# First attention of an audio tower: three heads' value products ahead of score groups three to five and five behind, in place of four and four

**Trace summary.** One profiled execution on the slowest core, in us unless ns is written; L12 is line 12 of the kernel. 1 busy time (PEld: TensorE's weight loads), 2 busy tenths in 40 slices (PEclk: granted clock), 3 DMA queues, 4 the chain that ended last, 5 costly groups with the idle time before them and its releaser, 6 DMA issues. The chain is left out here.

```text
span 951.5 us, 18121 instructions
## 1 busy us (share of the span) xinstructions
PE 738.2 (78%) x5402; PEld 597.9 (63%) x5414; DVE 717.6 (75%) x2305; ACT 574.2 (60%) x1340; POOL 112.0 (12%) x99
## 2 busy tenths in 40 slices
PE   7988825677776888886745999999858898777786
PEld 5766624666765777775632676667635666546676
DVE  5788578899999999996355777777537889757774
ACT  2555457898999999998301655566514666433332
POOL 2112000000000000000000121111104555300000
PEclk8999965899999778887856999999978999889998
DMA  4305010000010000000000000000000000000001
GB/s 151 122 22 185 2 11 4 6 7 6 6 8 7 7 6 6 6 3 6 1 1 1 1 1 0 0 0 0 1 1 1 0 0 1 1 1 0 0 1 45
DMA packets 54328, 14.86 MB, mean 16 GB/s; under 512 B 51088, under 2 KB 53264, under 8 KB 53392
## 3 DMA queue, kind: packets, MB, share of 16 engines
q1 hardware_dynamic: 54288, 14.37, 6.2%
HBM read 6.89 MB, written 1.05 MB: 8 GB/s over the span
## 5 line engine op out<-in xcount | busy, mean ns | idle before, releaser
L717 PE MATMUL psum<-QK,Qd 128*128 (+12 forms) x512 | 101.3, 357 | 39.0 <-DVE top L874 36.9
L717 PEld LDWEIGHTS psum<-QK,Qd 128*128 128x128 f32 x512 | 93.9, 233 | 50.4 <-DVE top L874 33.9
L745 PE MATMUL psum<-PT,Vm 128*128 128x128 f32 (+1 forms) x512 | 95.5, 343 | 9.2 <-issue 7.1
L1220 POOL TENSOR_TENSOR Wn<-Wn,winv 128x1024 f32<-128x1024 f32 x16 | 30.4, 1901 | 539.4 <-DVE winv L1259 539.4
L786 ACT ACTIVATE Ex<-S,top 128x256 f32<-128x256 f32 (+15 forms) x256 | 80.3, 395 | 15.2 <-DVE top L874 15.1
L745 PEld LDWEIGHTS psum<-PT,Vm 128*128 128x128 f32 x512 | 79.1, 201 | 16.1 <-issue 10.1
L796 ACT ACTIVATE Ex<-Ex,scale 128x256 f32<-128x256 f32 (+15 forms) x256 | 78.1, 398 | 11.3 <-DVE Ex L893 11.3
L874 DVE CUSTOM_DVE_ANT_0 S<-psum,causal 128x256 f32<-128x256 f32 (+15 forms) x256 | 61.4, 296 | 26.6 <-PE psum L717 17.0
L883 DVE TENSOR_TENSOR_SCAN Ex<-tables_sb,Ex 128x2176 f32<-128x2176 f32 x16 | 75.0, 4685 | 5.0 <-ACT Ex L786 5.0
L729 PE MATMUL psum<-W,S 128*128 128x128 f32 x384 | 60.7, 321 | 5.3 <-ACT PT L829 2.9
L729 PEld LDWEIGHTS psum<-W,S 128*128 128x128 f32 x384 | 55.8, 173 | 7.2 <-issue 3.1
(11 more groups left out here) (291 smaller groups left out, 1739.2 us busy)
## 6 DMA issues: line engine op xcount, KB each, us to landing
tables_sb<-tables SPq DMA_DIRECT2D x1, 2176.0 KB, 8.2
chunks<-x_chunks SPq DMA_DIRECT2D x16, 128.5 KB, 2.1
Qd<-S SPq DMA_DIRECT2D x2, 1024.0 KB, 4.9
Vm<-S SPq DMA_DIRECT2D x2, 1024.0 KB, 4.6
Qd<-QK SPq DMA_DIRECT2D x128, 8.0 KB
W<-weights SPq DMA_DIRECT2D x1, 1842.0 KB, 12.6
Vm<-V SPq DMA_DIRECT2D x32, 32.0 KB, 2.3
out<-h_all SPq DMA_DIRECT2D x1, 1024.0 KB, 3.9
```

The source lines that it names most:

```text
L717: last = t_.matmul(psum[:, (u * NB + n) % 2, at:at + SPAN[j]], Qd[:, u, j].rearrange("p h q -> p (h q)"), QK[:, bass.ds(b * ROWS, SPAN[j]) ...
L745: last = t_.matmul(psum[:, 6 + u, kb * P:ROWS], vm[kb], mine, start=(h == 0 and kb == 0), stop=(h == H - 1 and kb == 0), skip_group_check= ...
```

**Timings so far.**

| what | value |
|---|---|
| median of 3 runs | 953.0 us (952.85 to 955.46) |
| the profiled execution | 953.28 us, span 951.5 us |
| mean granted TensorE clock | 0.888 |
| TensorE matmul busy | 738.2 us (78%) |
| VectorE busy | 717.6 us (75%) |
| ScalarE busy | 574.2 us (60%) |
| first attention, about | 140 to 450 us of the span |

**Computes.**

```python
q, k, v = (proj(q_w, q_b), proj(k_w, k_b), proj(v_w, v_b))
scores = jnp.einsum('bhqd,bhkd->bhqk', q, k) / jnp.sqrt(jnp.float32(dk))
mask = jnp.tril(jnp.ones((s, s), bool))
p_ = jax.nn.softmax(jnp.where(mask, scores, -1e+32), axis=-1) * mask
distcum = jnp.cumsum(p_, axis=-1)
disttotal = p_.sum(-1, keepdims=True)
...
dist = jax.lax.stop_gradient(jnp.sqrt(jnp.clip((disttotal - distcum) * pos, 0.0)))
total_effect = jnp.clip(jnp.exp(dist * gamma), 1e-05, 100000.0)
scores = jnp.where(mask, scores * total_effect, -1e+32)
p = jax.nn.softmax(scores, axis=-1)
...
out = jnp.einsum('bhqk,bhkd->bhqd', p, v)
```

**Change tried.** The split of the heads between the two calls of `weighted_values` goes from 4 and 4 to 3 and 5. No instruction is added or taken away; the two products of the fourth head move behind the three score groups. The split has effect in turns 2 to 14, in which both kinds of work exist.

```diff
@@ -758,11 +758,11 @@
 
                     def step(b, u, there):
                         if there(-2):
-                            weighted_values(b - 2, u, range(0, H // 2))
+                            weighted_values(b - 2, u, range(0, 3))
                         if there(1):
                             scores(b + 1, 1 - u, range(2, NB))
                         if there(-2):
-                            weighted_values(b - 2, u, range(H // 2, H))
+                            weighted_values(b - 2, u, range(3, H))
                         if there(-1):
                             transposes(b - 1, 1 - u, (0, 1))
                         if there(-2):
```

**Outcome.** The edit hardly moved the run time (+0.34%).

| | before | after |
|---|---|---|
| median | 953.55 us (19 runs, 951.11 to 957.49) | 956.85 us (19 runs, 955.75 to 960.67) |
| ratio | | 1.0034, 95% interval 1.0024 to 1.0044 |
| the profiled execution, its span | 953.28 us, 951.5 us | 957.93 us, 956.1 us |

The change costs 3.3 us.

The account below looks back on a forecast made before the run. VectorE was taken to pace the steady first attention, busy 18.61 of 20 us. Over 13 turns, 0.3 us lost against up to 1.3 us won meant about no change: 953.2 us, range 950.0 to 957.0.

Parts of the forecast that it names:

- The steady turn: First attention, 13 turns of about 20.7 us: moving one head, 0.72 us, behind the score groups leaves 0.02 us lost a turn.
- ScalarE taking that back out of its other waits: Behind the score groups: the reciprocal starts 0.72 us later; waits of 0.44 and 0.26 us for row minima absorb 0.70 us.
- The rival that the lateness would enter each turn: ScalarE cannot use its waits: 0.72 us enters each of 13 turns, 9.4 us, giving 962 us; slower by over 0.3% had 0.20.
- the pause was counted as free: Ahead of the third score group: TensorE's idle time grows from 1.24 to about 1.96 us; at most 0.1 us a turn to win.
- a shift of a microsecond or two in later stages: TensorE's changed pauses may shift where its granted clock, 0.91, falls, and with it later stages by a microsecond or two.

**Why the time rose, and where the prediction was wrong.**

The main cause: moving a head behind the score groups lengthens TensorE's pause ahead of them from 1.2 to 1.9 us in a steady turn, and with the longer pause the granted clock is at its lower level, 1.2 GHz, in single turns just while TensorE computes the score groups and the heads behind them, which VectorE and ScalarE wait for. The change took 956.85 us against 953.55 us. With the pause brought back to 1.2 us by three spare products ahead of the first head, and five heads still behind the groups, the kernel took 953.62 us, a ratio of 1.0001 (0.9983 to 1.0019) to the kernel before, where the change has 1.0034 (1.0024 to 1.0044). The spare products shorten the pause and add activity at once; which of the two keeps the clock up was not separated.

- **The steady turn: right in its outcome.** The forecast had VectorE pacing the turn, its wait of 0.72 us for the third score group untouched, the wait of ScalarE's reciprocal of the softmax sums growing by 0.7 us, and ScalarE taking that back out of its other waits. In the trace after, VectorE's wait is 0.72 us, the reciprocal's 1.34 or 1.42 us instead of 0.69 or 0.77 us, and turns last 20.56 and 20.69 us as before. One detail was wrong: of ScalarE's two waits for row minima only that of 0.44 us went, that of 0.26 us stayed, and the rest came out of a gap of 0.24 us between two copies of the probabilities (2.16 us for the pair before, 1.92 us after). The rival that the lateness would enter each turn and give 962 us is refuted by these turns, and by the 953.62 us of the kernel with five heads behind and the short pause.
- **The step that failed: the pause was counted as free.** The prediction called TensorE's idle time ahead of the score groups harmless and let it grow to 1.96 us (1.88 us measured). The clock was mentioned only as a shift of a microsecond or two in later stages. It cost time in the attention itself: the granted clock from 381 to 391 us was 0.67 and then 0.65 where the kernel before had 1.00 and 0.98. The mean clock of the stage, 0.87 from 140 to 430 us against 0.85 before, does not show this, as the kernel before has its low stretches behind another pause, where VectorE does not wait for TensorE.
- **The term that was missing.** In such a turn the five-head product takes 5.6 instead of 3.5 us, so the reciprocal waits 3.6 instead of 1.4 us. ScalarE had 0.7 us to give, not 2.9. VectorE, which paces the turn, then waits 0.73 us for the fourth score group and 1.09 us for the decay effects. The one slow steady turn cost 1.98 us and turn 2, the first with all the work, about 1.2 us, 3.1 us together from the first scan to the last. The end of the stage gave 0.8 us back.
- **Turn 2 is not explained by the length of the pause.** There the clock fell in both kernels, after 3.0 us of pause before and 3.8 us after. Before, it was back by 176 us, ahead of the heads behind the groups; after, it stayed at 0.50 from 171 to 180.5 us. With one head left out behind the groups, in the turns that hold them, the pause was 3.65 us, and with three spare products ahead of the first head in all turns it was 3.78 us; yet in both the clock was back ahead of the heads behind the groups. What decides this was not found.
- **Five heads or the pause?** The pause is needed: with the short pause five heads cost nothing. With the long pause and only four heads behind (one left out) the kernel took 954.87 us, ratio 1.0008 (0.9993 to 1.0022), and its one slow turn cost 1.4 us; the loss is smaller than with five heads, and the interval includes none at all. Whether five heads make a slow turn dearer stays open: 1.98 us with five stands against 1.4 us with four, but a kernel with four and four heads and twelve spare products before the projection lost 1.8 us in its slow turn.
- **How much of the 3.3 us this is.** In the traced executions the attention is 2.2 us longer. How many slow turns an average execution has was not measured, as each trace shows one execution, so that all 3.3 us of the medians lie in such turns is not shown.
- **Later stages.** The forecast had a microsecond or two there. The traced execution lost another 2.5 us from the passage into the mixture of experts on, partly at a lower clock (32 small products took 2.39 instead of 1.42 us). That this follows from the later arrival of the stage is argued, not shown. That execution took 957.93 us, above the median, so the median may hold less of it. That the time stayed within the range of 950.0 to 957.0 us, by 0.15 us, was in part luck: the sum in it said about no change.

The Trainium skill, page "TensorE: Matmul & The Clock Gate", section "Part 1: The HAM clock gate (the "warmup" mystery)", says that the array's clock is gated by how busy TensorE has recently been, and that one kernel's number of slow products varies from run to run. The traces agree as far as they go: in the slow turns the lower level came during the pause or up to 1.4 us behind it, the same pause of 1.9 us was followed by a slow turn at 381 us and by none at 257 us, and the mean granted clock of the 19 executions of the kernel after lay anywhere from 0.889 to 0.898.

**What to carry to other kernels.**

When work moves off an engine's idle side, write down the new length of each TensorE pause beside the old one, and look at what runs right after it: if the pacing engine waits for those products, price them once at the lower clock. A steady turn that balances to the hundredth is not enough, and neither is the mean clock of a stage; compare the lengths of all turns between two traces, as here 3.1 us sat in two of thirteen. And an experiment that adds work must add it only where the engine has slack: with three spare products ahead of the first head in every turn, the last turns, in which TensorE itself sets the pace, took 3.3 us longer, which is just the difference that was looked for.

**What the runs showed of the hardware.**

The same low clock cost nothing in one place of a turn and much in another. In the kernel before, a pause of 4.1 us before the projection was followed by a low clock in every steady turn, where it cost nothing: the twelve records of the first two score groups behind it took 2.5 to 4.1 us instead of 2.14 us, and VectorE did not wait for them. In the kernel after, a pause of 1.9 us ahead of the other score groups was followed by a low clock in one steady turn, which cost 1.98 us. In steady turns, the three traces with pauses of up to 1.4 us there (the kernel before and the two with three spare products ahead of the first head) have no slow turn; of the five in which most of these pauses are 1.75 to 2.6 us long, four have one each.

Filling the pause before the projection with twelve spare products did not help. The products behind it ran faster and the pause ahead of the score groups grew to 2.4 to 2.6 us; the kernels took 959.1 us (3 and 5 heads) and 958.8 us (4 and 4). Each had a slow steady turn, but most of the second one's loss lies behind the last head output of the attention and has no known cause.
